# GpSimd adds the two hyperbolic tangents of six of eight attention score tiles

## The chip, the cores and the metric

The program runs on the eight cores of one Trainium2 chip, each with an equal share of the work and no traffic between them. The metric is the device time of the slowest core in microseconds (us). A profiled execution also has a span, from the first to the last instruction that the trace shows; the time is a little longer than the span.

## The reference, cut to what matters

The input x has 4 sequences of 1024 tokens with 128 features. Three blocks follow one another, each on a layer-normalised copy of x:

```
x = x + 0.5 * ffn(layernorm(x))
x = x + attention(layernorm(x))
x = x + 0.5 * ffn(layernorm(x))
ffn(h)       = s2 * (relu(s1 * (relu(s0 * ([h, -h] @ W0)) * 2 @ W1)) * 2 @ W2)     # weights are +1 or -1
qk           = q @ k^T
theta        = 0.5 + 0.2*sigmoid(qk) + 0.15*tanh(qk) + 0.1*relu(qk)
attention(x) = softmax(theta) @ v @ Wo^T + bo
```

The sigmoid is written as a tanh of half the argument, so that each score needs `tanh(qk/2)`, `tanh(qk)` and `relu(qk)`, and the sum of the three (up to a common factor) goes through an exponential. The output must agree with a float32 computation.

## The kernel before, in words

**Tiles.** Core 2b+h has the 512 queries of half h of sequence b, and keys and values of all 1024 tokens. The first feed-forward block is done for four *units* of 256 tokens (0 to 3), the last one for two (4 and 5, the core's own 512 tokens). Each float32 operand of the large matmuls is split in a high part (ScalarE rounds it) and a low part (VectorE subtracts), so `xn_t`, `h1`, `h2`, `key_t` and `query_t` each cost one ScalarE and one VectorE instruction per bank: `h1_high` and `h1_low` and so on.

**Attention.** `scores(h, j, ...)` makes the 128x512 tile of query block j (0 to 3) against the keys of half h (0 or 1), in three matmuls on query and key parts. On each of these eight tiles then work: `tanh_half` and `tanh_full` on ScalarE (`tanh_h`, `tanh_f`), `relu_max` on VectorE (L671, it reads PSUM and also gives the row's largest score), `add_full` on VectorE (L681, it adds the scaled `tanh_f` to `terms`), `shift_add` on VectorE (L676, it subtracts the largest score over both halves and adds `tanh_h`), `transpose_theta` on TensorE (L1009), `exps` on ScalarE, and `attend_both` on TensorE (L1014). `add_full` comes before `shift_add` for all eight tiles, and both read two SBUF tensors. The relu of half 1 takes the row's maximum of half 0 along, so `shift_add(h, j)` needs both halves' `relu_max`.

**Around it.** Between the first block and the attention VectorE also has the chain of each unit: `residual` (L633), `statistics` (L646), `aggregate` (L651), then two GpSimd instructions (`reciprocal_std`, L344 and L347), then `normalise` (L656). `transpose_keys` on TensorE, `key_high` on ScalarE (L413) and `key_low` on VectorE (L661) bring it to the scores. GpSimd otherwise makes constants at the start, the last weights (L351, one 128x512 instruction) and the small `token_factor` steps (L332 to L338); it has nothing to do from the fourth `reciprocal_std` to the last block.

**What sets the order.** Each engine runs one list of calls, written out by hand in its block and in order; tables such as `SHIFT_ADD` at the file's top hold the order of each kind of step and give the semaphore value `nth(TABLE, key)` that a waiter needs. Nothing moves at run time: if the head of an engine's list waits, all behind it wait. Eight PSUM banks of 2 KB a partition are handed from step to step by the `..._BANK` tables.

Of the kernel before, what the change touches and what calls it, by code (L numbers as in the profile page):

```python
# [42 lines left out]
TANH_HALF = [(0, 0), (0, 1), (0, 2), (1, 0), (1, 1), (1, 2), (0, 3), (1, 3)]  # L43
TANH_FULL = [(0, 0), (0, 1), (0, 2), (1, 0), (1, 1), (0, 3), (1, 2), (1, 3)]
VALUE_OUT = [1, 2, 0, 3]
EXPS = [(0, 1), (0, 0), (1, 0), (1, 1), (0, 2), (1, 2), (0, 3), (1, 3)]
STATISTICS = [(1, 0), (0, 0), (2, 0), (3, 0), (0, 1), (1, 1), (2, 1), (3, 1), (5, 2), (4, 2)]
X_LOW = [0, 1, 2, 3, 4, 5]
FIRST_DVE = [1]
MIDDLE_DVE = [0, 1, 2, 3]  # L50
H1_LOW = [(0, 0), (0, 1), (1, 1), (1, 0), (2, 1), (2, 0), (3, 1), (3, 0), (4, 0), (4, 1), (5, 1), (5, 0)]
AGGREGATES = [(1, 0), (3, 0), (0, 0), (2, 0), (0, 1), (1, 1), (2, 1), (3, 1), (4, 2), (5, 2)]
H2_LOW = [(0, 0), (0, 1), (1, 0), (1, 1), (2, 0), (2, 1), (3, 1), (3, 0), (4, 0), (4, 1), (5, 1), (5, 0)]
# [4 lines left out]
RELU_MAX = [(0, 0), (0, 1), (0, 2), (1, 1), (1, 0), (1, 2), (0, 3), (1, 3)]  # L58
SHIFT_ADD = [(0, 1), (0, 0), (1, 0), (1, 1), (0, 2), (1, 2), (0, 3), (1, 3)]
THETA = [(0, 0), (0, 1), (0, 2), (1, 0), (1, 1), (1, 2), (0, 3), (1, 3)]  # L60
RECIPROCALS = [0, 1, 2, 3]
X2 = [0, 1, 2, 3]
RESIDUAL_TILES = [(5, 0), (5, 1)]
TOKEN_FACTORS = [1, 0, 2, 3, 4, 5]
RECIPROCAL_STDS = [0, 1, 2, 3]


W0_BANK = (6, 0)
S_BANK = 1
SIGN_BANK = 3  # L70
WO_BANK = 7
W_QUERY_BANK = 6
W_VAL_BANK = 6
X_BANK = (1, 4, 1, 6, 5, 5)
Z1_BANK = ((7, 6), (7, 3), (1, 0), (5, 6), (4, 6), (0, 1))
Z2_BANK = ((5, 2), (7, 3), (2, 0), (0, 3), (4, 2), (3, 5))
Y_BANK = (1, 1, 2, 1, 7)
Y_TILE_BANK = (6, 4)
FFN_T_BANK = (3, 1, 1, 1, 0)
KEY_BANK = (6, 5, 4, 6)  # L80
VALUE_BANK = (5, 5, 2, 2)
QUERY_BANK = (4, 2)
SCORE_BANK = ((0, 1, 3, 7), (0, 1, 3, 4))
THETA_BANK = ((6, 5, 3, 0), (6, 2, 2, 5))
ATT_BOTH_BANK = (1, 0, 3, 1)
# [7 lines left out]
def macaron_kernel(nc, x, w, b, bo, k0, k1, k2, s, out):  # L93
# [19 lines left out]
    with ExitStack() as ctx:  # L113
# [3 lines left out]
        def sem(name):  # L117
            return ctx.enter_context(nc.semaphore(name))
# [120 lines left out]
            sem("const_step"), sem("mag_step"), sem("factor_step"), sem("rstd_step"))  # L239
        out_done = sem("out_done")  # L240
# [58 lines left out]
        def _(pool):  # L299
# [56 lines left out]
            magnitudes()  # L356
            pool.wait_ge(k2_in, 16)
# [17 lines left out]
            pool.wait_ge(aggregates_done, nth(AGGREGATES, 5, 2))  # L375
# [3 lines left out]
        def _(act):  # L379
# [100 lines left out]
            query_weights_high()  # L480
# [3 lines left out]
            h2_high(3, 1)  # L484
            act.wait_ge(z2_ps, nth(LAYER_1, 3, 0))
# [15 lines left out]
            tanh_half(0, 0)
            act.wait_ge(key_low_done, nth(KEY_LOW, 2))
            key_full(2)
            act.wait_ge(values_ps, nth(VALUES, 1, 0))
            value_out(1)
            act.wait_ge(relu_max_done, nth(RELU_MAX, 0, 0))
            tanh_full(0, 0)
            act.wait_ge(relu_max_done, nth(RELU_MAX, 0, 1))
            tanh_full(0, 1)
            tanh_half(0, 1)  # L510
            act.wait_ge(keys_ps, nth(KEY_TRANSPOSES, 3))
            key_high(3)
            act.wait_ge(relu_max_done, nth(RELU_MAX, 0, 2))
            tanh_half(0, 2)
            tanh_full(0, 2)
            value_out(2)
            act.wait_ge(key_low_done, nth(KEY_LOW, 3))
            key_full(3)
            act.wait_ge(values_ps, nth(VALUES, 0, 0))
            value_out(0)  # L520
            act.wait_ge(relu_max_done, nth(RELU_MAX, 1, 0))
            tanh_full(1, 0)
            tanh_half(1, 0)
            tanh_full(1, 1)
            act.wait_ge(thetas_ps, nth(THETA_TRANSPOSES, 0, 1))
# [3 lines left out]
            exps(0, 0)
            tanh_full(0, 3)  # L530
            act.wait_ge(relu_max_done, nth(RELU_MAX, 1, 2))
            tanh_full(1, 2)
            value_out(3)
            tanh_half(1, 2)
            act.wait_ge(thetas_ps, nth(THETA_TRANSPOSES, 1, 0))
            exps(1, 0)
            tanh_full(1, 3)
            act.wait_ge(thetas_ps, nth(THETA_TRANSPOSES, 1, 1))
# [791 lines left out]
```

## Time and profile before

| | us |
|---|---|
| three runs | 70.73, 71.83 and 219.11; median 71.83 |
| the profiled execution's own time | 70.65 |
| its span, slowest core (6) | 68.5 |
| spans of the eight cores | 67.4 to 68.5 |
| granted TensorE clock, mean by core | 0.991 to 1.000 of full speed |

The page gives busy time by engine; a matmul's end is modelled, so what TensorE really costs is read from the distance between starts. The chain that ended last tells, for every stretch, which engine's queue everything waited for. Below, a *start-to-start* distance is that between two neighbouring pieces on one engine; a single instruction's duration overlaps its neighbour's by some 0.07 us.

### The profile page before, as it was taken

The page shows a single profiled execution, that of the slowest core. Times are in us where ns is not written, and L with a number is a line of the kernel's source. Part 1 is how long each engine was busy: PE and PEld are TensorE (multiplying, and loading weights), DVE is VectorE, ACT ScalarE, POOL GpSimd, SP SyncE. Part 2 cuts the span into 40 slices and gives each one's busy share as a digit, 9 for nine tenths or more (in the row PEclk, how much of TensorE's full clock was granted, in tenths as well). Part 3 has the DMA queues.
Part 4 walks back from the last instruction along what each step waited for, and adds up shares of the span by engine and source line. Part 5 has one row for each costly group of instructions (what it writes and reads, how often), then busy time and mean ns, then how long its engine had stood idle before and what let it go on. Part 6 is the DMA issues. An engine that isn't in the chain of part 4 may idle for free.

```text
span 68.5 us, 1362 instructions; the slowest of 8 cores (67.4 to 68.5 us)
## 1 busy us (share of the span) xinstructions
PE 64.2 (94%) x512; PEld 60.6 (89%) x512; DVE 51.9 (76%) x151; ACT 36.5 (53%) x77; POOL 13.9 (20%) x43
## 2 busy tenths in 40 slices
PE   5999999999999999999997988999999999999950
PEld 5958999999999999999984858979999999999940
DVE  0018799999149799999999999999996573754760
ACT  0723707661083653188869659999548323633500
POOL 5400061070700047682050000000000000006510
PEclk9999999999999999999999999999999999999996
DMA  0698600000000000000000000000000000000004
GB/s 0 177 218 195 166 11 10 0 0 0 0 0 0 0 5 0 10 0 0 0 5 0 0 0 0 0 0 10 0 0 0 0 0 0 0 10 0 0 10 143
DMA packets 2248, 1.66 MB, mean 24 GB/s; under 512 B 322, under 2 KB 2114, under 8 KB 2242
## 3 DMA queue, kind: packets, MB, share of 16 engines
q1 hardware_dynamic: 1826, 1.31, 7.9%
q10 hardware_dynamic: 416, 0.26, 1.2%
q8 instruction: 4, 0.07, 0.4%
q14 instruction: 2, 0.02, 0.1%
HBM read 1.31 MB, written 0.26 MB: 23 GB/s over the span
## 4 chain that ended last, share of the span: by engine, by line
PE 67%; DVE 27%; issue 1%; DVEq 0%
PE bank L948 39%; PE bank L1014 11%; PE bank L1009 6%; PE bank L1023 5%; DVE terms L671 5%; DVE h L622 4%; DVE x_sb L633 4%; DVE xn L656 3%; PE bank L916 3%; DVE stats L646 3%; DVE terms L681 3%; DVE key_t L661 2%; PE bank L927 2%; DVE mean_var L651 1%; DVE terms L676 1%
## 5 line engine op out<-in xcount | busy, mean ns | idle before, releaser
L948 PE MATMUL bank<-h,w 128*128 128x256 f32 x232 | 32.2, 286 | 0.0
L948 PEld LDWEIGHTS bank<-h,w 128*128 128x128 f32 x232 | 29.1, 189 | 0.0
L622 DVE SCALAR_TENSOR_TENSOR h<-bank,h 128x512 fp32r<-128x512 f32 x24 | 16.0, 682 | 7.4 <-ACT h L400 7.4
L400 ACT ACTIVATE h<-bank 128x512 fp32r<-128x512 f32 x24 | 13.6, 598 | 11.0 <-PE bank L948 10.7
L1014 PE MATMUL bank<-value,p_t 128*128 128x130 f32 x64 | 8.3, 277 | 0.0
L948 PE MATMUL bank<-xn_t,w 128*128 128x256 f32 x48 | 8.3, 285 | 0.0
L1014 PEld LDWEIGHTS bank<-value,p_t 128*128 128x128 f32 x64 | 7.8, 192 | 0.1
L948 PE MATMUL bank<-key_t,query_t 128*128 128x512 f32 x24 | 7.3, 421 | 0.5 <-ACT key_t L413 0.5
L332 POOL TENSOR_TENSOR token_scale<-mean_var,eps_mhalf 128x2 f32<-128x2 f32 x6 | 1.2, 195 | 32.3 <-DVE mean_var L651 32.3
L948 PEld LDWEIGHTS bank<-xn_t,w 128*128 128x128 f32 x48 | 6.7, 189 | 0.0
L436 ACT ACTIVATE p_t<-bank 128x512 f32<-128x512 f32 x8 | 4.8, 604 | 2.0 <-PE bank L1009 2.0
L676 DVE SCALAR_TENSOR_TENSOR terms<-terms,row_max,tanh_h 128x512 f32<-128x512 f32 x8 | 5.7, 744 | 0.0
L395 ACT ACTIVATE xn_t<-bank 128x256 fp32r<-128x256 f32 x6 | 2.3, 385 | 6.3 <-PE bank L916 6.2
L948 PEld LDWEIGHTS bank<-key_t,query_t 128*128 128x128 f32 x24 | 4.2, 189 | 1.3 <-ACT key_t L413 0.7
L681 DVE SCALAR_TENSOR_TENSOR terms<-tanh_f,terms 128x512 f32<-128x512 f32 x8 | 5.3, 681 | 0.0
L1009 PE MATMUL bank<-ident,terms 128*128 128x128 f32 x32 | 4.8, 275 | 0.5 <-DVE terms L676 0.4
L432 ACT ACTIVATE tanh_f<-bank 128x512 f32<-128x512 f32 x8 | 4.7, 613 | 0.7 <-DVE terms L671 0.7
L428 ACT ACTIVATE tanh_h<-bank 128x512 f32<-128x512 f32 x8 | 4.9, 610 | 0.2
L646 DVE BATCH_NORM_STATS2 stats<-x_sb 128x6 f32<-128x128 f32 x20 | 4.7, 282 | 0.1
L1009 PEld LDWEIGHTS bank<-ident,terms 128*128 128x128 f32 x32 | 3.6, 141 | 1.2 <-ACT value L424 0.8
L1023 PE MATMUL bank<-const-bfloat16-1.0 128*128 128x128 bf16 x32 | 3.7, 307 | 0.8 <-PEq L1318 0.8
L335 POOL TENSOR_TENSOR token_scale<-token_scale,eps_mhalf 128x2 f32<-128x2 f32 x6 | 4.3, 718 | 0.5
(77 smaller groups left out, 73.7 us busy)
## 6 DMA issues: line engine op xcount, KB each, us to landing
k_u<-k_dram ACTq DMA_DIRECT2D x2, 128.0 KB, 3.9
x_sb<-x_dram SPq DMA_DIRECT2D x2, 128.0 KB, 3.1
x_sb<-x_dram SPq DMA_DIRECT2D x1, 256.0 KB, 5.4
w_raw<-w_dram SPq DMA_DIRECT2D x1, 256.0 KB, 5.9
out_dram<-x_sb SPq DMA_DIRECT2D x2, 128.0 KB, 1.7
k_u<-k_dram SPq DMA_DIRECT2D x1, 128.0 KB, 3.7
k_u<-k_dram SPq DMA_DIRECT2D x1, 64.0 KB, 5.2
bo_wide<-bo_dram SPq DMA_DIRECT2D x1, 64.0 KB, 5.0
```

Of the source, the lines that this page charges most:

```text
L400: nc.scalar.activation(out_ap, z, ACT.Relu).then_inc(done, 1)
L428: nc.scalar.activation(tanh_h[:, h, j, :], score_ps(h, j), ACT.Tanh, scale=0.5).then_inc(tanh_half_done, 1)
L432: nc.scalar.activation(tanh_f[:, h, j, :], score_ps(h, j), ACT.Tanh).then_inc(tanh_full_done, 1)
L436: nc.scalar.activation(p_t[:, h, j, :], theta_ps(h, j), ACT.Exp, scale=K_RELU).then_inc(exps_done, 1)
L622: nc.vector.scalar_tensor_tensor(out_ap, z, 0.0, high.bitcast(F32), ALU.max, ALU.subtract).then_inc(done, 1)
L646: last = nc.vector.bn_stats(stats[:, ln, j, :], x_sb[:, j, :])
L676: nc.vector.scalar_tensor_tensor(terms[:, h, j, :], terms[:, h, j, :], row_max[:, 1, j:j + 1], tanh_h[:, h, j, :], ALU.subtract, ALU.add). ...
L681: nc.vector.scalar_tensor_tensor(terms[:, h, j, :], tanh_f[:, h, j, :], K_TANH / (K_SIGMOID / 2), terms[:, h, j, :], ALU.mult, ALU.add).th ...
L948: last = nc.tensor.matmul(out_ap, lhs, rhs, start=(n == 0 and bool(at & START)), stop=(n == len(made) - 1 and bool(at & DONE)), skip_group ...
L1009: last = nc.tensor.transpose(theta_ps(h, j)[:, cols], terms[:, h, j, cols], ident[:])
L1014: last = nc.tensor.matmul(att_both_ps(j), p_t[:, h, j, t * P:(t + 1) * P], value[:, h * NJ + t, :], start=(t == 0 and bool(at & START)), s ...
L1023: nc.tensor.matmul(bank[b_][:, 0:P], ones, ones, start=True, stop=True)
```

## The change

Two new GpSimd instructions per tile, for six of the eight tiles, scale `tanh_f` and add it to `tanh_h` in place. VectorE's `shift_add` of these six then waits for `tanh_sums`, and their `add_full` is gone; tiles (1,2) and (1,3) keep it. All engines' lists, the order tables and the bank tables are new.

```diff
-THETA = [(0, 0), (0, 1), (0, 2), (1, 0), (1, 1), (1, 2), (0, 3), (1, 3)]
+THETA = [(1, 2), (1, 3)]
+TANH_SUMS = [(0, 1), (0, 0), (1, 1), (1, 0), (0, 2), (0, 3)]
-SCORE_BANK = ((0, 1, 3, 7), (0, 1, 3, 4))
-THETA_BANK = ((6, 5, 3, 0), (6, 2, 2, 5))
+SCORE_BANK = ((1, 0, 7, 1), (3, 6, 0, 2))
+THETA_BANK = ((5, 3, 3, 5), (3, 6, 0, 4))
...
+            def tanh_sum(h, j):
+                k = TANH_SUMS.index((h, j))
+                nc.gpsimd.tensor_scalar(tanh_f[:, h, j, :], tanh_f[:, h, j, :], K_TANH / (K_SIGMOID / 2), 1.0,
+                                        ALU.mult, ALU.mult).then_inc(sum_step, 1)
+                pool.wait_ge(sum_step, k + 1)
+                nc.gpsimd.tensor_tensor(tanh_h[:, h, j, :], tanh_h[:, h, j, :], tanh_f[:, h, j, :],
+                                        ALU.add).then_inc(tanh_sums, 1)
...
             reciprocal_std(3)
+            pool.wait_ge(tanh_full_done, nth(TANH_FULL, 0, 1))
+            tanh_sum(0, 1)
+            pool.wait_ge(tanh_half_done, nth(TANH_HALF, 0, 0))
+            tanh_sum(0, 0)
+            pool.wait_ge(tanh_full_done, nth(TANH_FULL, 1, 1))
+            tanh_sum(1, 1)
+            pool.wait_ge(tanh_full_done, nth(TANH_FULL, 1, 0))
+            tanh_sum(1, 0)
+            pool.wait_ge(tanh_half_done, nth(TANH_HALF, 0, 2))
+            tanh_sum(0, 2)
+            pool.wait_ge(tanh_half_done, nth(TANH_HALF, 0, 3))
+            tanh_sum(0, 3)
             pool.wait_ge(aggregates_done, nth(AGGREGATES, 4, 2))
...
             relu_max(1, 0)
+            dve.wait_ge(tanh_sums, nth(TANH_SUMS, 0, 1))
             dve.wait_ge(relu_max_done, nth(RELU_MAX, 1, 1))
             shift_add(0, 1)
             dve.wait_ge(relu_max_done, nth(RELU_MAX, 1, 0))
+            dve.wait_ge(tanh_sums, nth(TANH_SUMS, 0, 0))
             shift_add(0, 0)
-            dve.wait_ge(tanh_full_done, nth(TANH_FULL, 1, 0))
-            add_full(1, 0)
-            dve.wait_ge(tanh_full_done, nth(TANH_FULL, 1, 1))
-            add_full(1, 1)
             dve.wait_ge(scores_ps, nth(SCORES, 1, 2))
             relu_max(1, 2)
...
```

VectorE, from the second `key_low` (before: L661, now L685) to the first `shift_add` (L676, now L700), before:

```order
L661 SCALAR_TENSOR_TENSOR key_t<-bank,key_t 128x256
L651 BN_AGGR mean_var<-stats 128x2 x2
L671 TENSOR_SCALAR terms,row_max<-bank 128x512 x2
L656 TENSOR_SCALAR xn<-x_sb,mean_var,rstd 128x128 x2
L671 TENSOR_SCALAR terms,row_max<-bank 128x512
L681 SCALAR_TENSOR_TENSOR terms<-tanh_f,terms 128x512
L661 SCALAR_TENSOR_TENSOR key_t<-bank,key_t 128x256
L681 SCALAR_TENSOR_TENSOR terms<-tanh_f,terms 128x512 x2
L671 TENSOR_SCALAR terms,row_max<-bank,row_max 128x512 x2
L676 SCALAR_TENSOR_TENSOR terms<-terms,row_max,tanh_h 128x512 x2
```

and now (L695 is `relu_max`, L691 `query_low`, L680 `normalise`, L705 `add_full`):

```order
L695 TENSOR_SCALAR terms,row_max<-bank 128x512
L691 TENSOR_TENSOR query_t<-bank,query_t 128x256
L680 TENSOR_SCALAR xn<-x_sb,mean_var,rstd 128x128 x2
L695 TENSOR_SCALAR terms,row_max<-bank 128x512
L685 SCALAR_TENSOR_TENSOR key_t<-bank,key_t 128x256 x2
L695 TENSOR_SCALAR terms,row_max<-bank 128x512
L695 TENSOR_SCALAR terms,row_max<-bank,row_max 128x512 x2
L700 SCALAR_TENSOR_TENSOR terms<-terms,row_max,tanh_h 128x512 x2
L695 TENSOR_SCALAR terms,row_max<-bank,row_max 128x512
L700 SCALAR_TENSOR_TENSOR terms<-terms,row_max,tanh_h 128x512
L695 TENSOR_SCALAR terms,row_max<-bank 128x512
L705 SCALAR_TENSOR_TENSOR terms<-tanh_f,terms 128x512
```

Three `add_full` ahead of the first `shift_add` are gone, the last `normalise` stands two rows earlier, and both late `key_low` stand together behind it.

TensorE, where scores pass over to transposes of theta (L1009, now L1027) and attention products (L1014, now L1032), with values (L993, now L1011) between; before:

```order
L948 MATMUL bank<-key_t,query_t 128x512 x9
L993 MATMUL bank<-w_val,key_f 128x128 x2
L948 MATMUL bank<-key_t,query_t 128x512 x3
L1009 MATMUL bank<-ident,terms 128x128 x4
L993 MATMUL bank<-w_val,key_f 128x128
L1009 MATMUL bank<-ident,terms 128x128 x4
L948 MATMUL bank<-key_t,query_t 128x512
L1014 MATMUL bank<-value,p_t 128x130 x8
```

and now:

```order
L966 MATMUL bank<-key_t,query_t 128x512 x8
L1011 MATMUL bank<-w_val,key_f 128x128
L966 MATMUL bank<-key_t,query_t 128x512 x5
L1011 MATMUL bank<-w_val,key_f 128x128
L966 MATMUL bank<-key_t,query_t 128x512 x3
L1027 MATMUL bank<-ident,terms 128x128 x8
L1032 MATMUL bank<-value,p_t 128x130 x4
L1027 MATMUL bank<-ident,terms 128x128 x4
L1032 MATMUL bank<-value,p_t 128x130 x4
```

All scores and values now stand ahead of the first transpose of theta, and from there transposes and products alternate tile by tile.

GpSimd behind the fourth `reciprocal_std` (L347, L350), now:

```order
L350 TENSOR_TENSOR rstd<-rstd,eps_mhalf 128x2
L355 TENSOR_SCALAR tanh_f<-tanh_f 128x512
L358 TENSOR_TENSOR tanh_h<-tanh_h,tanh_f 128x512
L355 TENSOR_SCALAR tanh_f<-tanh_f 128x512
L358 TENSOR_TENSOR tanh_h<-tanh_h,tanh_f 128x512
```

This pair stands there six times, ahead of the last two `token_factor`.

## Rows read from the trace of the kernel before

**Rows 1.** Page, part 1: busy time, share and instructions by engine.

```profile
PE 64.2 (94%) x512; PEld 60.6 (89%) x512; DVE 51.9 (76%) x151; ACT 36.5 (53%) x77; POOL 13.9 (20%) x43
```

**Rows 2.** Stretches of core 6: length, then busy time of PE, PEld, DVE, ACT, POOL.

```profile
22.80:31.30 8.50, 8.50 (x75) 8.50 (x74) 8.22 (x30) 4.63 (x12) 5.07 (x12) 1.00 0.01 3
31.30:41.26 9.96, 9.07 (x53) 7.24 (x51) 9.93 (x32) 7.68 (x20) 0.89 (x2) 1.00 0.00 1
41.26:54.68 13.42, 13.38 (x114) 12.80 (x115) 12.15 (x27) 10.30 (x21) 0.00 (x0) 1.00 0.00 1
```

**Rows 3.** Chain that ended last, core 6: start, length, what.

```profile
11.99 10.60 PE bank L948 x90
...
22.59 0.23 PE bank L984 x2
...
24.07 0.59 DVE h L622
24.66 0.16 DVE mean_var L651 x2
...
40.45 0.67 DVE terms L676
...
41.26 0.63 PE bank L1009 x4
...
46.41 1.79 PE bank L1014 x16
...
53.78 0.90 PE bank L1014 x8
...
55.73 9.09 PE bank L948 x78
```

**Rows 4.** Groups by line and form, VectorE, core 6: busy, mean ns of one.

```profile
L676 DVE SCALAR_TENSOR_TENSOR terms<-terms,row_max,tanh_h 128x512 f32<-128x512 f32 x8 | 5.7, 744 | 0.0
L681 DVE SCALAR_TENSOR_TENSOR terms<-tanh_f,terms 128x512 f32<-128x512 f32 x8 | 5.3, 681 | 0.0
```

**Rows 5.** Timeline of VectorE, core 6: start, duration, instruction.

```profile
31.30 0.41 DVE L661 SCALAR_TENSOR_TENSOR key_t<-bank,key_t 128x256 fp32r<-128x256 f32 x1
...
37.82 1.28 DVE L681 SCALAR_TENSOR_TENSOR terms<-tanh_f,terms 128x512 f32<-128x512 f32 x2
39.02 0.74 DVE L671 TENSOR_SCALAR_CACHE_REDUCE terms<-bank,row_max 128x512 f32<-128x512 f32 x1
...
40.37 1.41 DVE L676 SCALAR_TENSOR_TENSOR terms<-terms,row_max,tanh_h 128x512 f32<-128x512 f32 x2
```

**Rows 6.** Timeline of ScalarE and TensorE, core 6.

```profile
35.27 1.21 ACT L432 ACTIVATE tanh_f<-bank 128x512 f32<-128x512 f32 x2 [0.53 <-DVE terms L671]
...
36.89 0.38 ACT L413 ACTIVATE key_t<-bank 128x256 fp32r<-128x256 f32 x1
...
37.33 2.36 PE L948 MATMUL bank<-key_t,query_t 128*128 128x512 f32 x9 [0.47 <-ACT key_t L413]
```

**Rows 7.** Groups by line and form, GpSimd, core 6.

```profile
L332 POOL TENSOR_TENSOR token_scale<-mean_var,eps_mhalf 128x2 f32<-128x2 f32 x6 | 1.2, 195 | 32.3 <-DVE mean_var L651 32.3
...
L351 POOL TENSOR_SCALAR w<-k_u 128x512 fp32r<-128x512 uint8 x1 | 0.6, 621 | 0.1
```

**Rows 8.** Timeline of core 7, GpSimd and VectorE around 10 us.

```profile
9.73 0.62 POOL L351 TENSOR_SCALAR w<-k_u 128x512 fp32r<-128x512 uint8 x1 [0.33 <-DMA k_u<-k_dram]
...
10.01 0.61 DVE L591 TENSOR_SCALAR w<-k_u,half_sign 128x512 fp32r<-128x512 uint8 x1
```

**Rows 9.** Timeline of core 6, the same weights, and GpSimd's powers beside `normalise`.

```profile
10.42 0.47 DVE L591 TENSOR_SCALAR w<-k_u,half_sign 128x512 fp32r<-128x512 uint8 x1
...
28.20 0.71 POOL L347 TENSOR_TENSOR rstd<-rstd,eps_mhalf 128x2 f32<-128x2 f32 x1
...
29.07 0.59 DVE L656 TENSOR_SCALAR xn<-x_sb,mean_var,rstd 128x128 f32<-128x128 f32 x2
...
29.15 0.80 POOL L335 TENSOR_TENSOR token_scale<-token_scale,eps_mhalf 128x2 f32<-128x2 f32 x1
```

More of the change, by code:

```diff
@@ L504, in _ @@
+            value_out(2)
             act.wait_ge(values_ps, nth(VALUES, 1, 0))
             value_out(1)
+            act.wait_ge(keys_ps, nth(KEY_TRANSPOSES, 3))
+            key_high(3)
             act.wait_ge(relu_max_done, nth(RELU_MAX, 0, 0))
             tanh_full(0, 0)
[L508 to L513, printed above, removed]
@@ L529, in _ @@
[L529 to L532, printed above, removed]
+            tanh_full(1, 3)
+            tanh_half(1, 2)
             value_out(3)
-            tanh_half(1, 2)
+            act.wait_ge(thetas_ps, nth(THETA_TRANSPOSES, 1, 1))
+            exps(1, 1)
+            tanh_half(1, 3)
             act.wait_ge(thetas_ps, nth(THETA_TRANSPOSES, 1, 0))
             exps(1, 0)
-            tanh_full(1, 3)
-            act.wait_ge(thetas_ps, nth(THETA_TRANSPOSES, 1, 1))
@@ L763, in _ @@
             residual(1)
+            query_weights_low()
+            aggregate(3, 0)
             dve.wait_ge(residual_done, nth(RESIDUALS, 1))
@@ L843, in _ @@
+            shift_add(1, 0)
+            dve.wait_ge(theta_done, nth(THETA, 1, 2))
             dve.wait_ge(tanh_half_done, nth(TANH_HALF, 1, 2))
-            dve.wait_ge(theta_done, nth(THETA, 1, 2))
             shift_add(1, 2)
+            dve.wait_ge(tanh_half_done, nth(TANH_HALF, 1, 3))
+            relu_max(1, 3)
+            dve.wait_ge(tanh_sums, nth(TANH_SUMS, 0, 2))
+            shift_add(0, 2)
+            dve.wait_ge(relu_max_done, nth(RELU_MAX, 1, 3))
+            add_full(1, 3)
+            dve.wait_ge(both_attends_ps, nth(ATTENDS_BOTH, 1))
@@ L846, in _ @@
+            reciprocal_both(1)
+            dve.wait_ge(theta_done, nth(THETA, 1, 3))
+            shift_add(1, 3)
             dve.wait_ge(both_attends_ps, nth(ATTENDS_BOTH, 0))
             reciprocal_both(0)
-            dve.wait_ge(relu_max_done, nth(RELU_MAX, 0, 3))
-            add_full(0, 3)
             dve.wait_ge(rden_done, nth(RECIPROCALS, 0))
             attention_out_both(0)
-            dve.wait_ge(both_attends_ps, nth(ATTENDS_BOTH, 1))
-            reciprocal_both(1)
-            relu_max(1, 3)
@@ L876, in _ @@
             attention_out_both(3)
+            dve.wait_ge(h1_high_done, nth(H1_HIGH, 4, 0))
+            h1_low(4, 0)
             dve.wait_ge(x2_done, nth(X2, 3))
             statistics(5, 2)
+            dve.wait_ge(statistics_done, nth(STATISTICS, 5, 2))
+            aggregate(5, 2)
             dve.wait_ge(x_high_done, nth(X_HIGH, 5))
             x_low(5)
+            dve.wait_ge(h1_high_done, nth(H1_HIGH, 5, 0))
+            h1_low(5, 0)
             statistics(4, 2)
```

654 lines of the change are left out of this document (311 added, 343 removed).

## Prediction

> **What bounds the kernel now.** The page's first part [rows 1] shows TensorE busy for 94% of the span and VectorE for 76%: averages, so I went on to the stretches [rows 2]. From 22.80 to 31.30 and from 41.26 to 54.68 TensorE has no idle time to speak of (8.50 of 8.50, 13.38 of 13.42). From 31.30 to 41.26 it is VectorE that is full (9.93 of 9.96) while TensorE is busy for 9.07 and its weight loads for only 7.24. The chain [rows 3] agrees: TensorE up to the transposes at 22.59, then VectorE until the `shift_add` at 40.45, then TensorE from 41.26 to the end (the last 78 matmuls take 9.09 us without a gap). So two things can make the program shorter: the VectorE queue ahead of 41.26, and nothing behind it except what keeps TensorE fed. There TensorE takes 0.44 us for a tile's transposes and 0.90 for its products (half of 1.79, and 0.90 at 53.78), 1.34 a tile; VectorE spends about 1.94 a tile on relu, add and shift, of which the relus of half 0 lie earlier.
>
> **The clean saving.** From start to start an `add_full` costs VectorE 0.60 us (37.82 to 39.02 for two), a `relu_max` 0.675 (39.02 to 40.37 for two), a `shift_add` 0.67 [rows 3, 5]; the means of 681 and 744 ns [rows 4] include overlap. Six adds go: 3.6 us of VectorE.
>
> Ahead of the first `shift_add` three go, 1.8 us; the other instructions from `key_low(1)` at 31.30 are the same set. So `shift_add(0, 1)` could start at 40.37 - 1.8 = 38.57 and `shift_add(0, 0)` end at 39.9. TensorE can't use all of that. Half 1's scores need `key_high(3)`, for which TensorE waited until 37.33 [rows 6]. In the new list `normalise(3)` has one relu (about 0.6) and one `key_low` (0.41 [rows 5] less the overlap of 0.07) fewer ahead of it: 0.9 us sooner, so 36.4. Behind that stand 15 score matmuls at 0.24 (37.33 to 39.52 for nine) and two values at 0.22: 4.05 us, so the first transpose of theta can go at 40.45, against 41.26, and with 0.46 us of scores and values already done that stood behind it before. What follows then depends on `exps(0, 0)`, which comes on ScalarE behind three tanh: about 41.8 for the first product. From there I walked the lists with 0.44 and 0.90: the last product ends at 52.95. Before, it ended at 54.68 with 0.35 us of other matmuls done that now come later, so 54.33. Saving 1.4 us.
>
> **The stretch before.** In the new TensorE list the first transposes of feed-forward output stand six matmuls (0.118 each, 10.60 us over 90 [rows 3]) nearer the start, but the second ones at the same count. In VectorE's list between the first residual and `key_low(1)`, one `h1_low` (0.59) has moved ahead into its idle time, and two pairs of `aggregate` (0.16 each) have moved in. Net 0.25 us sooner. The start of the program (keep-warm 33 for 32 matmuls, sign behind the first transposes, a statistics step ahead of the middle weights) I cost at nothing: TensorE waits there for x and k0, and its work is the same; 0.3 us either way goes into the range. The tail has the same 8 + 2 + 8 matmuls and the same residual steps: nothing.
>
> **GpSimd's price.** No row shows a full-size two-operand instruction of GpSimd. The one-operand one of the same size takes 0.62, a two-element add 0.195 [rows 7]. Lower bound for the add of two tiles 0.62; upper 1.24, twice that; I take 1.05, the fixed 0.195 and twice the slope of 0.426. The Trainium skill, GPSIMD Engine Reference, section 3.1, gives 4497 ns for 2048 elements, a quarter of which is 1.12; by it each sum would be 0.07 longer. With 0.07 between instructions a sum takes 0.62 + 0.07 + 1.05 + 0.07 = 1.81 us. The first can start at 35.35, as `tanh_full` did at 35.27 [rows 6], the second when ScalarE has done both tanh of (0, 0), 37.35; six end at about 46.3 if nothing disturbs them. That is fast enough: `shift_add(0, 3)`, the last, comes at 47.8 in the walk.
>
> **Contention, the term that decides.** On core 7 [rows 8] GpSimd's 128x512 instruction ran from 9.73 to 10.35, VectorE's on the same kind of data began at 10.01 and took 0.61, where core 6's took 0.47 [rows 9]. Beside two `normalise` GpSimd's power took 0.80 instead of 0.71 [rows 9]. So the engines hold each other up, in both directions, when both work in SBUF. 10.01 + 0.14 = 10.15: GpSimd held VectorE for the first 0.42 of its 0.62, until 0.2 before its recorded end. By that I hold 0.42 for the scaling and 0.85 for the add, and 0.55 for a VectorE `shift_add` or `add_full`, which read two SBUF tensors; relus and `key_low` read PSUM and go free. That `shift_add` behaves like the weights' instruction is a guess: no row has it beside a large GpSimd instruction.
>
> The Trainium skill, SBUF — State Buffer, section "two separate sides", says that VectorE and GpSimd take a shared pair of ports under an exclusive lock, for two-SBUF-input instructions too, for the whole instruction. The 0.14 on core 7 is less than a hold to the recorded end (0.34) would cost.
>
> Walk with these holds: `shift_add(0, 1)` waits from 38.57 to 38.88; the scaling of (1, 1) waits for it; its add waits for `shift_add(0, 0)` and ends at 41.45; `shift_add(1, 1)` ends at 42.15, (1, 0) at 45.2, (0, 2) at 48.7, (0, 3) at 51.25, where the undisturbed walk has 41.9, 43.8, 45.8 and 48.4. TensorE, in order, stands still for 1.4 us ahead of theta (1, 0) and 0.7 ahead of theta (0, 2); the last product ends at 54.95, 0.6 us later than before.
>
> **Sum.** All against this execution's 70.65 us (68.5 of span and 2.15 around it); the three runs' lowest is 70.73, their median 71.83. With contention: 70.65 - 0.25 + 0.6 = 71.0. The largest single piece, 1.4 us off, is paid back by 2.0 us of waits.
>
> **Rivals.**
> *Clean* (chance 0.35): `shift_add` doesn't feel GpSimd. For it: the weights' instruction has one SBUF input and is quicker than the adds of the same size (0.47 [rows 9] against 0.68 [rows 4]), so it may use the memory in another way than `shift_add` does. Against: the powers in rows 9 were held too. Time: 70.65 - 1.4 - 0.25 = 69.0.
> *Longer sums* (0.18): GpSimd's add at 1.24 or more and the hold lasting to the end of the instruction. GpSimd and VectorE then alternate without overlap. Each of six sums is 0.19 longer: 1.1 on the path; each of twelve holds 0.2 longer, of which about half meets a waiting instruction: 1.2 more at most. 71.0 + 1.1 + 0.5 = 72.6. From a pair of 2.1 us (add 1.35) on, or with full holds, it is slower than before by over 2%. For it: VectorE has no idle time in which to take the delays (9.93 of 9.96; 12.15 of 13.42 behind). Against: the 0.14 of core 7.
> *Nothing moves* (0.05): GpSimd becomes the pacer, 1.81 us a sum against TensorE's 1.34 a tile, and gives back just what VectorE saved: 70.6.
>
> **How the numbers follow.** Likeliest, with 0.42: short holds, **71.0 us**, its own range 70.2 to 71.9. I put the range at 68.8 to 72.6: the clean case with its 0.2 for the start, up to the longer sums. A measurement of this kernel tells about 2%, 1.4 us: under 69.2 is faster, over 72.1 slower. Faster: seven tenths of the clean case and a little of the rest, 0.29. Slower: most of the longer sums and a tail of the likeliest, 0.21. Within: 0.50.
>
> **What would show it.** In the new trace: the add on L358 at 1.05 (0.62 to 1.24) and the scaling on L355 at 0.62; `shift_add` (L700) with a mean well over 744 ns, up to 1.2 us for those that start beside GpSimd, and `relu_max` (L695) at its old length; if L700 stays at 744, the contention term is void and the time is near 69. TensorE's first transposes of theta near 40.2 on the new clock, idle time ahead of L1027 behind it. `key_low(1)` at about 31.05 shows the early term. Wrong altogether if TensorE shows idle time before 22 us, or if ScalarE, with 7.68 and 10.30 us busy in the two stretches, holds the tanh that GpSimd waits for: then L355 waits for ScalarE and not for itself.

## The result, and the profile after

The change makes the program slower: 73.77 us median of four runs (73.61 to 73.92), where the kernel before has 71.33 as the median of its four and 70.73 as the lowest. The ratio is 1.0436 (95% interval 1.039 to 1.0483), some 3.1 us; it compares only executions in the faster of the program's two states, where the kernel before takes 70.7, and so is larger than 73.77 / 71.33. The time lies above the range of 68.8 to 72.6.

| | before | after |
|---|---|---|
| profiled execution's own time | 70.65 | 73.87 |
| span of its slowest core | 68.5 | 72.1 |
| VectorE busy | 51.9 | 53.4 |
| GpSimd busy | 13.9 | 27.1 |

The page's first part and two of its groups (busy us, mean ns of one, idle time ahead of them and who ended it), in the kernel after:

```profile
PE 65.3 (91%) x513; PEld 60.5 (84%) x513; DVE 53.4 (74%) x145; ACT 36.6 (51%) x77; POOL 27.1 (38%) x55
...
L358 POOL TENSOR_TENSOR tanh_h<-tanh_h,tanh_f 128x512 f32<-128x512 f32 x6 | 8.9, 1484 | 0.5
L1027 PE MATMUL bank<-ident,terms 128*128 128x128 f32 x32 | 4.9, 281 | 2.6 <-DVE terms L700 2.4
```

VectorE has six 128x512 instructions fewer than in [rows 1] and is busy 1.5 us longer. The reason stands in its groups by line and form, to be held against [rows 4]:

```profile
L700 DVE SCALAR_TENSOR_TENSOR terms<-terms,row_max,tanh_h 128x512 f32<-128x512 f32 x8 | 8.4, 1063 | 0.5 <-POOL tanh_h L358 0.5
...
L695 DVE TENSOR_SCALAR_CACHE_REDUCE terms<-bank,row_max 128x512 f32<-128x512 f32 x4 | 2.9, 743 | 0.0
L705 DVE SCALAR_TENSOR_TENSOR terms<-tanh_f,terms 128x512 f32<-128x512 f32 x2 | 2.9, 1454 | 0.0
L680 DVE TENSOR_SCALAR xn<-x_sb,mean_var,rstd 128x128 f32<-128x128 f32 x8 | 2.7, 379 | 0.2 <-POOL rstd L350 0.2
```

A `shift_add` takes 1063 ns where it took 744, an `add_full` 1454 where it took 681, while `relu_max`, which reads PSUM, is as it was. Idle time of VectorE in this stage is small (0.5 ahead of `shift_add`): by the profile's count it is hardly waiting, its instructions have become long. `normalise` is longer too, a mean of 379 ns against 341. TensorE pays, with 2.6 us of idle time ahead of the transposes of theta.

The chain that ended last no longer runs through VectorE alone. From 38.73 to 43.42 it is GpSimd's:

```profile
38.73 0.63 POOL tanh_f L355
39.43 1.29 POOL tanh_h L358
40.72 1.04 POOL tanh_f L355
...
41.83 1.59 POOL tanh_h L358
...
43.45 1.09 DVE terms L700
```

The timelines of the two engines where the loss is made, VectorE first (start, duration, instruction):

```profile
43.45 1.09 DVE L700 SCALAR_TENSOR_TENSOR terms<-terms,row_max,tanh_h 128x512 f32<-128x512 f32 x1 [0.49 <-POOL tanh_h L358]
44.46 0.68 DVE L695 TENSOR_SCALAR_CACHE_REDUCE terms<-bank 128x512 f32<-128x512 f32 x1
...
45.07 1.15 DVE L705 SCALAR_TENSOR_TENSOR terms<-tanh_f,terms 128x512 f32<-128x512 f32 x1
46.14 2.77 DVE L700 SCALAR_TENSOR_TENSOR terms<-terms,row_max,tanh_h 128x512 f32<-128x512 f32 x2
```

```profile
41.83 1.58 POOL L358 TENSOR_TENSOR tanh_h<-tanh_h,tanh_f 128x512 f32<-128x512 f32 x1
43.38 0.61 POOL L355 TENSOR_SCALAR tanh_f<-tanh_f 128x512 f32<-128x512 f32 x1
44.08 1.59 POOL L358 TENSOR_TENSOR tanh_h<-tanh_h,tanh_f 128x512 f32<-128x512 f32 x1
45.65 1.05 POOL L355 TENSOR_SCALAR tanh_f<-tanh_f 128x512 f32<-128x512 f32 x1
46.78 1.59 POOL L358 TENSOR_TENSOR tanh_h<-tanh_h,tanh_f 128x512 f32<-128x512 f32 x1
```

They take turns. `shift_add` at 43.45 stands recorded for 1.09 with 0.74 of work; GpSimd's scaling had begun at 43.38. Counted back from its end at 44.54, `shift_add` was let in at 43.80, 0.19 before the scaling's end at 43.99. GpSimd's add at 44.08 then takes 1.59 with 1.27 of work; `shift_add` was running. The `add_full` at 45.07 ends at 46.22, 0.55 after GpSimd's add has ended at 45.67: with 0.68 of its own it was let in at 45.54, 0.13 before that end. So a hold ends 0.1 to 0.2 before the recorded end. The `relu_max` at 44.46, in the middle of GpSimd's add, keeps its 0.68.

### The profile page after: what moved, and what is told of

Same layout as the page of the kernel before. It is cut to its first block, busy times and chain, and to the rows that moved or that the text cites. A ratio compares the mean times of both kernels' runs of the same rounds, so it can differ in the third digit from the quotient of the medians.

```text
span 72.1 us, 1367 instructions; the slowest of 8 cores (71.5 to 72.1 us)
## 1 busy us (share of the span) xinstructions
PE 65.3 (91%) x513; PEld 60.5 (84%) x513; DVE 53.4 (74%) x145; ACT 36.6 (51%) x77; POOL 27.1 (38%) x55
## 4 chain that ended last, share of the span: by engine, by line
PE 63%; DVE 17%; POOL 8%; DMA 4%; issue 2%; ACT 2%; DVEq 0%
PE bank L966 49%; DVE terms L700 7%; DMA x_sb<-x_dram 4%; POOL tanh_h L358 4%; PE bank L1032 4%; DVE terms L705 3%; PE bank L934 3%; POOL tanh_f L355 2%; PE bank L1002 2%; DVE terms L695 2%; PE bank L1027 2%; DVE x_sb L657 1%; PE bank L1007 1%; DVE xn L680 1%; PE bank L945 1%
## 5 line engine op out<-in xcount | busy, mean ns | idle before, releaser
L966 PE MATMUL bank<-h,w 128*128 128x256 f32 x232 | 31.5, 285 | 0.0
L358 POOL TENSOR_TENSOR tanh_h<-tanh_h,tanh_f 128x512 f32<-128x512 f32 x6 | 8.9, 1484 | 0.5
L700 DVE SCALAR_TENSOR_TENSOR terms<-terms,row_max,tanh_h 128x512 f32<-128x512 f32 x8 | 8.4, 1063 | 0.5 <-POOL tanh_h L358 0.5
L1032 PE MATMUL bank<-value,p_t 128*128 128x130 f32 x64 | 8.4, 276 | 0.2 <-ACT p_t L459 0.2
L1032 PEld LDWEIGHTS bank<-value,p_t 128*128 128x128 f32 x64 | 7.8, 192 | 0.5 <-ACT p_t L459 0.5
L1027 PE MATMUL bank<-ident,terms 128*128 128x128 f32 x32 | 4.9, 281 | 2.6 <-DVE terms L700 2.4
L1027 PEld LDWEIGHTS bank<-ident,terms 128*128 128x128 f32 x32 | 3.5, 141 | 3.6 <-DVE terms L700 3.6
L355 POOL TENSOR_SCALAR tanh_f<-tanh_f 128x512 f32<-128x512 f32 x6 | 4.6, 763 | 1.8 <-ACT tanh_h L451 1.5
L347 POOL TENSOR_TENSOR rstd<-mean_var,eps_mhalf 128x2 f32<-128x2 f32 x4 | 0.8, 196 | 10.3 <-DVE mean_var L675 10.3
```

What stands on the lines that cost most here:

```text
L355: nc.gpsimd.tensor_scalar(tanh_f[:, h, j, :], tanh_f[:, h, j, :], K_TANH / (K_SIGMOID / 2), 1.0, ALU.mult, ALU.mult).then_inc(sum_step, 1)
L358: nc.gpsimd.tensor_tensor(tanh_h[:, h, j, :], tanh_h[:, h, j, :], tanh_f[:, h, j, :], ALU.add).then_inc(tanh_sums, 1)
L700: nc.vector.scalar_tensor_tensor(terms[:, h, j, :], terms[:, h, j, :], row_max[:, 1, j:j + 1], tanh_h[:, h, j, :], ALU.subtract, ALU.add). ...
L966: last = nc.tensor.matmul(out_ap, lhs, rhs, start=(n == 0 and bool(at & START)), stop=(n == len(made) - 1 and bool(at & DONE)), skip_group ...
L1027: last = nc.tensor.transpose(theta_ps(h, j)[:, cols], terms[:, h, j, cols], ident[:])
L1032: last = nc.tensor.matmul(att_both_ps(j), p_t[:, h, j, t * P:(t + 1) * P], value[:, h * NJ + t, :], start=(t == 0 and bool(at & START)), s ...
```

## The experiments

Two theories are tested from here on. **Contention**: VectorE's instructions with two SBUF tensors and GpSimd's that read SBUF exclude each other, and that is the loss. **Lists and waits**: the new orders are worse, or what costs is the wait for GpSimd's longer chain. Ratios are those of each kernel to the kernel before on the same chip.

### The sums back on VectorE

```diff
-            pool.wait_ge(tanh_full_done, nth(TANH_FULL, 0, 1))
-            tanh_sum(0, 1)
...
-            dve.wait_ge(tanh_sums, nth(TANH_SUMS, 0, 1))
+            dve.wait_ge(tanh_full_done, nth(TANH_FULL, 0, 1))
+            add_full(0, 1)
...
             shift_add(0, 1)
```

> All lists and banks of the change, but the six sums are VectorE's add_full again, each right before its shift_add; GpSimd does none. Contention theory (VectorE's instructions with two SBUF tensors and GpSimd's exclude each other, which costs the change its 3 us): the time falls back to 70.2 to 71.2, shift_add (L700 of the change) back to a mean near 0.74. Rival, the new lists themselves are worse: 73 or more, as the change.

Measured: 73.32 us, ratio 1.0382 (1.0341 to 1.0423). The expectation failed, but it doesn't speak for the rival either. `shift_add` is back at a mean of 751 ns, so the contention is gone; the six adds, though, all stand directly ahead of their `shift_add`, none early as in the kernel before, and VectorE's queue is late for another reason (TensorE again idle 2.5 us ahead of theta). I hadn't thought of that when I chose their place. Of the two theories it decides nothing. Set beside the change it does say one thing: 1.0382 and 1.0436 have intervals that overlap, so in these lists six sums on GpSimd cost as much as six adds on VectorE directly ahead of their `shift_add`. The offload as such gained nothing.

### The six sums on GpSimd in the old lists

```diff
             reciprocal_std(3)
+            pool.wait_ge(tanh_half_done, nth(TANH_HALF, 0, 0))
+            pool.wait_ge(tanh_full_done, nth(TANH_FULL, 0, 0))
+            tanh_sum(0, 0)
...
-            dve.wait_ge(tanh_full_done, nth(TANH_FULL, 0, 0))
-            add_full(0, 0)
...
+            dve.wait_ge(tanh_sums, nth(TANH_SUMS, 0, 0))
             shift_add(0, 0)
```

> Lists and banks of the kernel before, but with the same six sums on GpSimd in the order in which ScalarE finishes the tanh, and the six add_full gone. Contention theory: 72.5 to 75, shift_add mean above 1.0, GpSimd's add 1.27 alone and 1.6 beside a shift_add. Rival, new lists at fault: 70 to 71.

Measured: 73.80 us, ratio 1.0433 (1.0374 to 1.0491), the same loss as the change. So the new orders and banks aren't needed for it. `shift_add` has a mean of 916 ns, less than expected (over 1.0), and GpSimd's adds 1411. Here contention and waits for GpSimd (1.2 us of VectorE's idle time) add up, and TensorE's clock comes on top, on some of the cores:

```profile
46.00:48.00 2.00, 0.58 (x5) 0.42 (x4) 1.40 (x3) 1.09 (x2) 0.50 (x1) 1.00 0.01 4
48.00:50.00 2.00, 1.97 (x13) 1.87 (x12) 1.89 (x5) 1.34 (x3) 0.06 (x1) 0.64 0.03 8
50.00:52.00 2.00, 2.00 (x11) 2.00 (x11) 0.52 (x2) 0.35 (x1) 1.83 (x2) 0.51 0.00 0
52.00:54.00 2.00, 2.00 (x20) 2.00 (x20) 1.73 (x6) 1.26 (x3) 0.00 (x0) 1.00 0.00 0
```

These are stretches of core 3 of that kernel; behind the length stand the busy times of PE, PEld, DVE, ACT and POOL, then the granted clock. TensorE was busy for only 0.58 of the two microseconds from 46, and from 48 to 52 it was granted 0.64 and then 0.51 of full speed, 1.2 instead of 2.4 GHz: 16 attention matmuls take 3.35 us instead of the 1.79 of [rows 3]. The change's own trace has no such stretch, so the two kernels do not lose their 3 us in quite the same way.

### `shift_add` with one SBUF tensor

```diff
-                nc.vector.scalar_tensor_tensor(terms[:, h, j, :], terms[:, h, j, :], row_max[:, 1, j:j + 1],
-                                               tanh_h[:, h, j, :], ALU.subtract,
-                                               ALU.add).then_inc(shift_add_done, 1)
+                nc.vector.tensor_scalar(terms[:, h, j, :], terms[:, h, j, :], row_max[:, 1, j:j + 1], None,
+                                        ALU.subtract, ALU.max,
+                                        accum_out=spare_max[:, h, j:j + 1]).then_inc(shift_add_done, 1)
```

> The change, but shift_add reads one SBUF tensor only (it leaves out the tanh sum; relu_max's form of instruction, with its row result into a spare column), and still waits for GpSimd. Contention theory: its mean falls from 1.06 to about 0.75, GpSimd's adds to 1.27, and the time to 70 to 71.5. Rival, it is the wait for GpSimd's longer chain (1.27 + 0.62 + gaps, 2.0 a sum) that costs: 72.5 to 73.8, with idle time of VectorE ahead of shift_add in place of the long instructions.

Measured: 70.66 us, ratio 1.0006 (0.9977 to 1.0035): the whole loss against the kernel before is gone, with all waits for GpSimd in place. The groups by form, VectorE's and then GpSimd's (L701 is `shift_add`, L706 `add_full`, L359 GpSimd's add, L356 its scaling):

```profile
L701 DVE TENSOR_SCALAR_CACHE_REDUCE terms<-terms,row_max 128x512 f32<-128x512 f32 x8 | 5.9, 740 | 0.4 <-POOL tanh_h L359 0.4
...
L706 DVE SCALAR_TENSOR_TENSOR terms<-tanh_f,terms 128x512 f32<-128x512 f32 x2 | 1.9, 926 | 0.0
```

```profile
L359 POOL TENSOR_TENSOR tanh_h<-tanh_h,tanh_f 128x512 f32<-128x512 f32 x6 | 7.7, 1277 | 0.5
L356 POOL TENSOR_SCALAR tanh_f<-tanh_f 128x512 f32<-128x512 f32 x6 | 4.7, 782 | 1.7 <-ACT tanh_h L452 1.5 <-ACT tanh_f L456 0.3
```

`shift_add` stands in the same places and takes as long as it did undisturbed, it reads one operand less, and the means are 740 and 1277. Two things were changed at once, though: the operand count and the form of instruction, here the one that also gives a row result. The probe below shows `normalise`'s form held with one SBUF operand, so the count alone doesn't free an instruction. Waits for GpSimd cost VectorE 0.4 us. The two `add_full` that still read two tensors are still long (926), and it is beside them that GpSimd's scaling is held (782).

### Two sums in place of six

```diff
-TANH_SUMS = [(0, 1), (0, 0), (1, 1), (1, 0), (0, 2), (0, 3)]
+TANH_SUMS = [(0, 1), (0, 0)]
```

> The change with only the sums of tiles (0,1) and (0,0) on GpSimd; the other four are add_full right before their shift_add. Contention theory: most of the loss goes with the four sums that ran beside shift_add and add_full: 70.5 to 71.8. Rival, a cost per sum that doesn't depend on what VectorE does: a third of the loss remains, 71.8.

Measured: 72.69 us, ratio 1.0286 (1.0243 to 1.0329). It is above both expectations, probably for the reason of the first experiment: the other four sums are `add_full` at the late place. It decides nothing.

### GpSimd work that nobody waits for, reading and only writing

Both are the kernel before with a call behind `reciprocal_std(3)`: in the first six times a pair on 128x512 tiles, in the second twelve fills of 128x1024.

```diff
+                nc.gpsimd.tensor_scalar(spare[:, 0, :], spare[:, 1, :], 1.5, 1.0,
+                                        ALU.mult, ALU.mult).then_inc(sum_step, 1)
+                pool.wait_ge(sum_step, 2 * k + 1)
+                nc.gpsimd.tensor_tensor(spare[:, 2, :], spare[:, 1, :], spare[:, 0, :],
+                                        ALU.add).then_inc(sum_step, 1)
```

```diff
+                nc.gpsimd.memset(spare[:, 0:2, :], 1.0).then_inc(sum_step, 1)
```

> The kernel before, and beside it six pairs of GpSimd instructions (scale, then add, 128x512 each) behind the fourth reciprocal_std, which read and write spare tiles of their own; nobody waits for them. Contention theory: 72 to 74, add_full and shift_add well above their 681 and 744 ns between 36 and 49 us, GpSimd's add at 1.27 or 1.6. Rival (the change loses by its waits and lists, not by contention): 70.6.

> The same, but GpSimd only writes: twelve fills of 128x1024. If the conflict is between reads of SBUF: 70.6 with add_full and shift_add at their old means. If any GpSimd work in SBUF stops VectorE: as the one with reads, 72 to 74.

Measured: with reads 76.04 us in the profiled execution, the lowest of four (up to 78.09), over 5 us above the kernel before; with fills 70.72, ratio 1.0002 (0.9977 to 1.0027), though GpSimd was busy for 11.5 us in them (12 fills of 955 ns). VectorE's groups with reads beside them, then with fills:

```profile
L694 DVE SCALAR_TENSOR_TENSOR terms<-tanh_f,terms 128x512 f32<-128x512 f32 x8 | 8.4, 1066 | 0.0
L689 DVE SCALAR_TENSOR_TENSOR terms<-terms,row_max,tanh_h 128x512 f32<-128x512 f32 x8 | 8.1, 1042 | 0.0
```

```profile
L685 DVE SCALAR_TENSOR_TENSOR terms<-terms,row_max,tanh_h 128x512 f32<-128x512 f32 x8 | 5.7, 741 | 0.0
L690 DVE SCALAR_TENSOR_TENSOR terms<-tanh_f,terms 128x512 f32<-128x512 f32 x8 | 5.3, 679 | 0.0
...
L665 DVE TENSOR_SCALAR xn<-x_sb,mean_var,rstd 128x128 f32<-128x128 f32 x8 | 2.7, 455 | 0.0
```

No list, bank or wait of the other engines differs from the kernel before, and no data is shared. For the instructions with two SBUF inputs it is GpSimd's reading that collides. With reads the loss is above the expected 72 to 74: VectorE has sixteen such instructions here where the change has ten, and TensorE is granted 0.79 of full speed from 41 to 45 us and 0.83 from 45 to 50, so part of the loss is likely the clock's.

Fills are not free for every form. The last line is `normalise`, a mean of 455 ns beside fills and 341 before. The pair of `normalise(3)`, which starts just after the first fill, takes 0.97 or 0.98 us on each of the eight cores, where each took 0.60 before. The program's time doesn't show these 0.4 us.

The Trainium skill (SBUF — State Buffer, section "Who interferes with whom") says that a VectorE instruction with two SBUF inputs contends with a GpSimd instruction that reads SBUF and not with one that only writes it. These two kernels agree: 1042 and 741 ns for `shift_add`.

### Each pair of forms by itself

A piece behind the last step of the kernel before, in which the two engines work on spare 128x512 tiles, each alone and then together.

```diff
+            for k, work in enumerate(([], [probe_scale] * 2 + [probe_add] * 3, [probe_add] * 4, [probe_add] * 4,
+                                      [probe_add] * 4, [probe_scale] * 6, [probe_fill] * 6)):
+                nc.gpsimd.memset(probe_s[:], 1.0).then_inc(gate_g, 1)
+                pool.wait_ge(gate_g, k + 1)
+                pool.wait_ge(gate_v, k + 1)
```

> The kernel before with a piece behind its last step, where VectorE and GpSimd work on 128x512 spare tiles, first each alone, then at the same time: VectorE's two-SBUF form (shift_add) beside GpSimd adds, its PSUM form and relu_max's form beside adds, its one-SBUF form (normalise) beside adds, the two-SBUF form beside GpSimd scalings, and beside fills. Contention theory: two-SBUF form and one-SBUF form alternate with GpSimd (each step up to 1.2 longer), PSUM form and relu_max's form keep 0.68. A hold to the end of GpSimd's instruction gives a sum of both; the short hold of the prediction (0.85 of 1.05) leaves 0.2 a step of overlap.

This kernel ran once, 110.91 us with the piece behind it. VectorE's timeline: L931 is the two-SBUF form, L935 the same with one operand in PSUM, L939 the form of `normalise`, L943 that of `relu_max`, here with its one operand in SBUF. Then GpSimd's: L385 is an add, L388 a scaling.

```profile
67.68 1.41 DVE L931 SCALAR_TENSOR_TENSOR terms<-probe_v,row_max 128x512 f32<-128x512 f32 x2
...
70.33 0.87 DVE L939 TENSOR_SCALAR terms<-probe_v,row_max 128x512 f32<-128x512 f32 x2
...
77.72 8.20 DVE L931 SCALAR_TENSOR_TENSOR terms<-probe_v,row_max 128x512 f32<-128x512 f32 x6
...
85.96 4.04 DVE L935 SCALAR_TENSOR_TENSOR terms<-bank,row_max,probe_v 128x512 f32<-128x512 f32 x6
...
89.92 0.68 DVE L943 TENSOR_SCALAR_CACHE_REDUCE terms<-probe_v 128x512 f32<-128x512 f32 x1
...
91.32 7.39 DVE L939 TENSOR_SCALAR terms<-probe_v,row_max 128x512 f32<-128x512 f32 x8
...
98.75 4.80 DVE L931 SCALAR_TENSOR_TENSOR terms<-probe_v,row_max 128x512 f32<-128x512 f32 x5
...
104.81 4.07 DVE L931 SCALAR_TENSOR_TENSOR terms<-probe_v,row_max 128x512 f32<-128x512 f32 x6
```

```profile
72.58 1.21 POOL L388 TENSOR_SCALAR tanh_f<-probe_g 128x512 f32<-128x512 f32 x2 [4.72 <-DVE probe_max L952]
73.75 3.70 POOL L385 TENSOR_TENSOR tanh_f<-probe_g 128x512 f32<-128x512 f32 x3
...
77.83 6.88 POOL L385 TENSOR_TENSOR tanh_f<-probe_g 128x512 f32<-128x512 f32 x4 [0.34 <-DVE probe_max L952]
...
86.07 5.05 POOL L385 TENSOR_TENSOR tanh_f<-probe_g 128x512 f32<-128x512 f32 x4 [1.33 <-DVE probe_max L952]
...
98.88 5.74 POOL L388 TENSOR_SCALAR tanh_f<-probe_g 128x512 f32<-128x512 f32 x6 [1.32 <-DVE probe_max L952]
```

Alone, a two-SBUF instruction takes 0.67 from start to start and a GpSimd add 1.23. Together, six and four of them take 8.2 us; one after the other they would take 6 x 0.67 + 4 x 1.23 = 8.9. They overlap by 0.7, some 0.1 at each of about eight changes of turn, where the expectation put 0.2 for the short hold. Scalings hold as well: five two-SBUF instructions beside six scalings end after 5.9 us (98.75 to 104.62), where one after the other would take 5 x 0.67 + 6 x 0.60 = 7.0, again some 0.1 of overlap a change. With one operand in PSUM six take 4.04 beside the same adds, 0.67 each: nothing is lost. The form of `relu_max` keeps its 0.68 beside them. The form of `normalise` (0.43 each alone) is held, eight in 7.39. Beside fills the two-SBUF form takes its 0.67 again.

### No sums at all, in the new and in the old lists

Six `add_full` and GpSimd's sums are left out on both engines (the full tanh of six tiles is not added): what a perfect offload would give.

```diff
-            dve.wait_ge(tanh_sums, nth(TANH_SUMS, 0, 1))
+            dve.wait_ge(tanh_full_done, nth(TANH_FULL, 0, 1))
             dve.wait_ge(relu_max_done, nth(RELU_MAX, 1, 1))
+            dve.wait_ge(tanh_half_done, nth(TANH_HALF, 0, 1))
             shift_add(0, 1)
```

> The change with the six sums left out on both engines (tanh of the full score of six tiles is not added): what the new lists give if the sums cost nothing. My walk of the clean case says 69.0, and that is what contention then takes away, 4.7 us. Rival, the new lists are no better than the old ones even then (the last reciprocal_std holds the last normalise at 35.8, as in the change): 70.3 to 71.

> The kernel before with the same six sums left out on both engines: what 3.6 us less of VectorE is worth in the old lists. If the old lists are as good as the new ones for that: 70.0 to 70.3, as the new lists with no sums. If the new orders are what makes the relief usable: 70.5 to 70.7, no gain.

Measured: new lists 70.13 us, ratio 0.9932 (0.9903 to 0.9962); old lists 70.41, ratio 0.9975 (0.9956 to 0.9994). Neither is near 69.0; the first lies just below the rival's 70.3 to 71, the second between its two expectations. VectorE's timeline in the new lists (L668 `normalise`, L688 `shift_add`), and TensorE's chain into the first product (L1026):

```profile
35.31 0.61 DVE L668 TENSOR_SCALAR xn<-x_sb,mean_var,rstd 128x128 f32<-128x128 f32 x2 [0.16 <-POOL rstd L350]
...
39.28 1.41 DVE L688 SCALAR_TENSOR_TENSOR terms<-terms,row_max,tanh_h 128x512 f32<-128x512 f32 x2
```

```profile
41.26 0.49 ACT tanh_h L439
41.75 0.50 ACT p_t L447
42.24 0.04 issue
42.29 1.16 PE bank L1026 x8
```

The first `shift_add` starts at 39.28, 1.1 us ahead of the 40.37 of [rows 5], where three adds fewer should have given 1.8. TensorE's first product waits for ScalarE until 42.29.

### Contention without the wait

```diff
-                nc.gpsimd.tensor_tensor(tanh_h[:, h, j, :], tanh_h[:, h, j, :], tanh_f[:, h, j, :],
+                nc.gpsimd.tensor_tensor(spare[:, 1, :], tanh_h[:, h, j, :], spare[:, 0, :],
...
-            dve.wait_ge(tanh_sums, nth(TANH_SUMS, 0, 1))
+            dve.wait_ge(tanh_full_done, nth(TANH_FULL, 0, 1))
+            dve.wait_ge(tanh_half_done, nth(TANH_HALF, 0, 1))
```

> The change, but GpSimd's six sums go to spare tiles and VectorE takes tanh_h without the full tanh (six tiles), waiting for ScalarE alone: contention without the wait for GpSimd. With sums free the lists gave 70.1. If contention is nearly all of the loss: 72.5 to 74, shift_add mean 1.05. If the wait for the longer chain is half of it: 71.5 to 72.3.

Measured: 73.16 us, ratio 1.0362 (1.0336 to 1.0387), `shift_add` with a mean of 1221 ns, as contention had it. Together with the no-sums kernel this cuts the result in pieces, in the new lists. The kernels ran on different chips, so the steps go by the ratios, times 70.7 us:

| | ratio | step, us |
|---|---|---|
| kernel before | 1 | |
| new lists, sums left out | 0.9932 | -0.5 |
| + GpSimd's sums beside VectorE, nobody waits | 1.0362 | +3.0 |
| + VectorE waits for the sums (the change) | 1.0436 | +0.5 |

### One and two sums in the old lists

> The kernel before with one sum, (0,0), on GpSimd, where VectorE has normalise, relus and key_low beside it and only two add_full to meet. Gives VectorE 0.6 us back in the queue that bounds the stretch before 41 us. Contention theory: what it gains (0.6) it loses on normalise (0.35) and one add_full (up to 1): 70.5 to 71.2. Without contention: 70.2.

> The same with (0,0) and (0,1): the second sum's instructions meet the third add_full and both first shift_add. Contention theory: 71 to 72.5, more than twice the loss of one sum. Without contention: 70.0.

Edited as the six sums in the old lists, with (0,0), and with (0,0) and (0,1). Measured: one sum ratio 0.9997 (0.9975 to 1.0019), 70.7 us; two sums ratio 1.0019 (0.9984 to 1.0054), 70.8 us. Neither can be told from the kernel before. In both traces `shift_add` (743 and 744) and `add_full` (682) are untouched and `normalise` has gone from 341 to a mean of 388 and 386. With two sums it is GpSimd that was held, its adds with a mean of 1540 ns. So two sums came out below the 71 to 72.5 of the contention theory, which had VectorE's instructions held, and above the 70.0 of the other. No version with all sums was found that beats the kernel before.

## Why the prediction was wrong, point by point

The forecast was 71.0 us, no change that can be told; it is 73.8 and clearly slower. Contention is the term that decides, as the prediction had it, but it is larger than forecast, and the saving it was set against was mostly not there.

**What bounds the kernel.** It was read rightly for the kernel before. In the change the bound moves: the chain runs through GpSimd's sums from 38.73 to 43.42, then through VectorE's `shift_add` until 52.79, and only then through TensorE to the end, where the forecast had TensorE from the first transposes on, with 2 us of waits.

**The clean saving: wrong, 1.65 us forecast (1.4 and the early 0.25), 0.5 measured** (no sums, new lists). Two sub-steps failed. The first is `normalise(3)` 0.9 us sooner. Taking a relu and a `key_low` from in front of it moves it up against its own input, GpSimd's `reciprocal_std(3)`, which comes a microsecond behind the last `aggregate`. It starts at 35.81 in the change and at 35.31 with no sums, each time after a wait of 0.16 for L350, where the kernel before has it at 35.76 with two relus as cover. I had counted instructions ahead of it in its own queue and not what it waits for once they are gone. The second is ScalarE's tanh ahead of the first exponential, which I put at a first product at 41.8 (on the old clock, 41.55 with the early 0.25) and which gave 42.29.

**The stretch before: not confirmed.** `key_low(1)` was to stand at 31.05. It stands at 31.61 on core 5, the slowest of the change, at 31.08 to 31.54 on its other seven cores, and at 30.55 to 31.22 in the no-sums kernel, whose lists are the same up to there. The kernel before has it at 30.52 to 31.30. So the cores of one execution differ by more than the forecast's 0.25, and no gain can be told. The six matmuls nearer the start did arrive (the first `transpose_ffn` at 22.09 on the chain against 22.59), but TensorE was never idle between there and 31, so the same work behind it came no sooner; the queue in front of `residual(3)` even waited 0.26 for it.

**GpSimd's price: too low by 0.22 a sum.** The add takes 1.27 undisturbed, I took 1.05. Two values would have been nearer, both written down: the upper bound of 1.24, twice the one-operand row, and the 1.12 estimated from the Trainium skill, GPSIMD Engine Reference, section 3.1. The scaling's 0.62 was right.

**Contention: right in kind, too small.** That `shift_add` behaves like the weights' instruction of core 7 [rows 8], the part called a guess, is shown by the reads against the fills and by the pairs of forms; the one-input kernel agrees. The hold of 0.85 of 1.05 was the mis-sized term: GpSimd's add holds VectorE until 0.13 before its recorded end, 1.14 of 1.27. That is 0.29 a sum, 1.7 in six, on a queue without slack. Of the 0.29, 0.22 is the length of the add and only 0.07 the moment of release.

One term was left out. The prediction let relus and `key_low` go free and named `shift_add` and `add_full` as held; `normalise` it put at nothing, though [rows 9] had shown GpSimd's power held beside it. In the change `normalise(3)` meets GpSimd's first scaling and takes 0.93 instead of 0.60.

The distance can be added up on the traces. From `key_low(1)` to the first `shift_add` the walk had 7.27 us (31.30 to 38.57), the no-sums kernel has 8.13 and the change 8.48: 0.86 is the saving that was not there, 0.35 the held `normalise(3)`. With `key_low(1)` itself 0.31 later than 31.30, the first `shift_add` is 1.5 us late (40.09). From there to the end of the last one the walk had 12.7 us (38.57 to 51.25) and the trace has 14.0 (40.09 to 54.08), 1.3 more. The two make 2.8. The forecast's early 0.25 and a tenth or two behind the last `shift_add` bring it to the 3.2 by which the span is too long (72.1 against 71.0 - 2.15 = 68.85). The time is too long by only 2.9 in this execution, because the part outside the span was 1.8 and not 2.15.

Reading core 7's row again: the prediction had GpSimd's hold end 0.2 us before its recorded end, from a single event. The change shows 0.13 beside an add and 0.19 beside a scaling, so this step was nearly right. The Trainium skill, SBUF — State Buffer, section "two separate sides", says the whole instruction; these traces agree but for the last 0.1 to 0.2 us.

**The rivals.** *Clean* was void: the experiments exclude its mechanism, and with the sums left out the time is 70.1 and not 69.0. *Longer sums* is nearest to what came, with a chance of 0.18 and a price of 72.6; both were too low. The price was built on the same early start, and of the up to 1.2 us for longer holds it took 0.5. Its add of 1.24 or more was met (1.27) and its full holds nearly; the pair of 2.1 us was not (0.62 + 0.07 + 1.27 + 0.07 = 2.0 undisturbed). *Nothing moves* had GpSimd become the pacer at no loss: GpSimd is on the chain for 4.7 us, and the time is 3 us longer.

**What would show it.** Mean of L700 well over 744: 1063. L695 at its old length: 743. Idle time ahead of L1027: 2.6. First transposes near 40.2: 42.34, wrong. The last sign of being wrong came as well: L355 waited 1.8 us for ScalarE's tanh, 1.5 of it for `tanh_h`, and ScalarE stands on the chain just ahead of the sums (37.27 to 38.65).

## What to carry to other kernels

Before an elementwise step goes to GpSimd, list the VectorE instructions that will run beside it and look at their form and their SBUF inputs. Here those with two SBUF inputs, and `normalise`'s form with one, alternated with GpSimd's reads at nearly full length (8.2 us against 8.9 in series); those with an operand in PSUM, and `relu_max`'s form, lost nothing. GpSimd took 3.6 us of adds off VectorE and put 3.0 us of collisions and 0.5 us of waits on the path, because most instructions left on VectorE were of the colliding kind. And leave the piece out first: the kernel without the sums shows that a free offload was worth 0.5 us, whatever its price. An instruction moved forward in its own queue must be timed against its inputs as well.

## What the runs showed of the hardware that I had not expected

GpSimd's fills of SBUF, 11.5 us of them, cost the program nothing (ratio 1.0002) and leave VectorE's two-SBUF instructions at 741 and 679 ns, while reads of spare tiles that nobody needs cost over 5 us. But fills do hold `normalise`, 0.97 us for a pair in place of 0.60. A held instruction shows no idle time: it stands in the trace as longer, 1063 in place of 744 ns, so that VectorE looks busy where it is blocked. And the delay can have a second price, in TensorE's clock: in the old lists with six sums TensorE, busy for 0.58 of 2 us, was granted 0.51 of full speed some microseconds later, and 16 matmuls took 3.35 us in place of 1.79. Why the change itself kept its full clock with 2.6 us of idle time ahead of its transposes is left open.
